# Thirty throwaway products ahead of each attention, and scores issued before maxima

## The edit

Thirty products of the bf16 identity with a mask, 128x128 by 512 columns, go into the score buffers ahead of the first step of each attention; nothing reads them. In each half unit the scores are issued ahead of the maxima, where they came after them; the values stay last.

```diff
         AHEAD = 3
+        WARM = 30
...
+                    for i in range(WARM):
+                        nc.tensor.matmul(sT[i % 3][:, :], ident_b[:, :], mask_k[:, :].unsqueeze(1).to_broadcast([P, TPC, P]), start=True, stop=True)
                     for s in steps:
                         early, late = halves(s)
...
-                        hiding = maxima(early)
                         if s.unit is not None:
                             scores(s.unit, 0)
+                        hiding = maxima(early)
                         if hiding is not None:
                             hide_in_max(*hiding)
...
-                        hiding = maxima(late)
                         if s.unit is not None:
                             scores(s.unit, 1)
+                        hiding = maxima(late)
                         if hiding is not None:
                             hide_in_max(*hiding)
```

## The program it belongs to

```python
h = layernorm(x) * (1 + ca) + sa
x = x + ga * attn_1(h)                 # causal softmax attention, 16 heads of 16, rope
h = layernorm(x) * (1 + cb) + sb
x = x + gb * ffn(h)
# attn:  softmax(mask(q @ k.T / 4)) @ v, then the output projection
# ffn(x): x = x + attn_2(rmsnorm(x)) (4 key heads); x = x + sum_e comb[:, e] * (silu(x@w1[e]) * (x@w3[e])) @ w2[e]
```

## The kernel as it stood

| | |
|---|---|
| median of 3 runs | 4437.02 us (4429.37 to 4444.41) |
| profiled execution | 4427.57 us, span 4425.8 us |
| PE busy | 4215.2 us (95%) |
| DVE busy | 3215.9 us (73%) |
| ACT busy | 2759.1 us (62%) |
| row maxima on DVE (L716) | 2304 of 1136 ns, 2580.4 us |
| exponentials on ACT (L702) | 4608 of 560 ns, 2328.1 us |
| mean granted PE clock | 0.941 of full |
| first transfer of the first attention issued at | 190.46 us |

### One profiled run, no edit

The page is one execution under the profiler, slowest core; times in us unless marked ns, Lnnn a source line. Parts: engine busy times, 40 slices in busy tenths (PEclk is TensorE's granted clock), DMA queues, the critical chain, the costliest instruction groups (busy, mean ns, idle before and its releaser), DMA issues. The chain is left out here.

```text
span 4425.8 us, 99922 instructions
## 1 busy us (share of the span) xinstructions
PE 4215.2 (95%) x41582; PEld 2381.2 (54%) x41582; DVE 3215.9 (73%) x3528; ACT 2759.1 (62%) x5362; POOL 451.8 (10%) x350
## 2 busy tenths in 40 slices
PE   6799999999999999579999999999999979999999
PEld 4544444444444444454444444444444578888887
DVE  6688989989999981678998998999998042222233
ACT  2237887887888886223788788788888633333322
POOL 4300000000000000430000000000000023333332
PEclk8858999999999999775999999999999979999999
DMA  4400010001000000530000000000000110000001
GB/s 151 129 23 16 9 31 17 16 23 38 12 20 5 9 13 28 184 102 18 12 7 24 13 13 20 24 12 12 5 9 13 37 32 13 11 11 14 15 29 43
DMA packets 93873, 134.20 MB, mean 30 GB/s; under 512 B 15921, under 2 KB 51633, under 8 KB 93490
## 3 DMA queue, kind: packets, MB, share of 16 engines
q1 hardware_dynamic: 92338, 127.08, 9.6%
q10 hardware_dynamic: 1152, 1.57, 0.2%
HBM read 87.31 MB, written 39.85 MB: 29 GB/s over the span
## 5 line engine op out<-in xcount | busy, mean ns | idle before, releaser
L702 ACT ACTIVATE att_prob<-att_sT 128x512 f32<-128x512 f32 (+3 forms) x4608 | 2328.1, 560 | 729.6 <-PE att_sT L789 396.2
L716 DVE TENSOR_REDUCE att_part_max<-att_maxi 128x2 f32<-128x1024 f32 (+3 forms) x2304 | 2580.4, 1136 | 244.0 <-PE att_maxi L780 199.2
L818 PE MATMUL att_o_acc<-att_prob,store 128*17 128x256 f32 (+1 forms) x17408 | 1353.5, 385 | 2.8 <-ACT att_o_sb L693 1.1
L766 PE MATMUL att_maxi<-att_K,att_Q 48*128 48x512 f32 (+3 forms) x4608 | 1156.0, 503 | 61.4 <-DMA att_Q<-q_dram 34.5
L803 PE MATMUL att_sT<-att_Q,att_K 50*128 50x512 f32 (+3 forms) x4608 | 979.8, 398 | 1.5 <-ACT att_prob L702 1.5
L766 PEld LDWEIGHTS att_maxi<-att_K,att_Q 48*128 48x128 f32 x4608 | 451.9, 193 | 979.2 <-issue 727.0
L803 PEld LDWEIGHTS att_sT<-att_Q,att_K 50*128 50x128 f32 x4608 | 631.8, 191 | 86.6 <-ACT att_prob L702 45.2
L1210 DVE TENSOR_TENSOR moe_h<-moe_gated,moe_ps 128x512 f32<-128x512 f32 x192 | 132.2, 689 | 570.9 <-ACT moe_gated L1173 570.0
L818 PEld LDWEIGHTS att_o_acc<-att_prob,store 128*17 128x17 f32 x17408 | 315.3, 97 | 429.3 <-issue 218.6
L1173 ACT ACTIVATE moe_gated<-moe_ps 128x512 f32<-128x512 f32 x192 | 115.0, 599 | 396.1 <-PE moe_ps L1241 396.1
L890 POOL COPY out_As<-tok_a 128x1024 f32 x16 | 16.6, 1042 | 3149.0 <-PEq L947 3117.3
(11 more groups left out here) (134 smaller groups left out, 2810.2 us busy)
## 6 DMA issues: line engine op xcount, KB each, us to landing
att_Q<-q_dram SPq DMA_DIRECT2D x360, 64.0 KB, 2.4
q_dram<-qkv_parts SPq DMA_DIRECT2D x32, 512.0 KB, 3.2
att_K<-k_dram SPq DMA_DIRECT2D x192, 64.0 KB, 2.4
k_dram<-qkv_parts SPq DMA_DIRECT2D x16, 512.0 KB, 2.7
moe_raw<-w_all SPq DMA_DIRECT2D x24, 288.0 KB, 2.8
att_K<-k_dram SPq DMA_DIRECT2D x192, 32.0 KB, 1.9
qkv_xb<-x SPq DMA_DIRECT2D x8, 512.0 KB, 4.2
qkv_cos<-rope SPq DMA_DIRECT2D x8, 512.0 KB, 4.3
```

What stands on the lines that cost most here:

```text
L702: nc.scalar.activation(prob[:, u % NPROB, h, off:CHUNK], sT[q % 3][:, off:CHUNK], ACT.Exp, scale=DH ** -0.5).then_inc(exp_done, 1)
L716: nc.vector.reduce_max(part_max[n % 2][:, :, p, j, sb], tile[:, :, 0:width], AX.X).then_inc(taken, 1)
L766: mm = nc.tensor.matmul(maxi[ring % 2][:, half, 0:width], Q[rows, n % NQ, p, j * P:(j + 1) * P], K[rows, g % 2, p % KP, sb * CHUNK:sb * CH ...
L818: mm = nc.tensor.matmul(o_acc[32 * h:32 * h + DH + 1, a:b], V[:, kb, g * GROUP + h if MHA else g, :], prob[:, u % NPROB, h, a:b], start=u ...
```

## Timing with the edit

The kernel now needs 1.2% more time.

The changed kernel took 4491.16 us (median of 6 runs, 4472.84 to 4525.97), against 4439.55 us before (6 runs, 4424.18 to 4449.77). The ratio is 1.0122, with a 95% interval of 1.0094 to 1.015: slower by about 52 us.

The account below looks back on a forecast made before the run. PE was taken to bound steady attention, and DVE what a full clock could return. Zero for the order and 9 us returned by the products gave about 4428 us, range 4392 to 4448.

Parts of the forecast that it names:

- sets the pace: Steady part of attention: PE takes 1.23 us a half unit, against 1.14 us on DVE and 1.12 us on ACT.
- the wait for Q: Before the first attention: about 8.5 us of PE idle time hides the thirty products, else some 4 us in each attention.
- The full clock that they brought: At the beginnings of both attentions, about 160 us at half clock before: most of a full clock's return was not expected.
- the order was priced at zero: Attention's half units: scores ahead of maxima hardly changes what follows what on PE, so zero cost.
- both buffers have slack: Attention's half units: the reason given, with nearly equal product shapes, for pricing the new order at zero.
- The way that was named for slower: Scores behind values start 15 ns later than maxima did: 2304 half units pay 35 us, giving 4472 us; slower 0.14.
- the return of the products: Beginnings of both attentions: the clock raised by the thirty products returns 9 us, about a fifth of the bound.
- a bound of 42 us: Beginnings of both attentions: DVE, busy 4.33 of 5 us, limits a full clock's return to 13% of 316 us.

## Afterwards

### Why the prediction was wrong

**The steps that held.** In the steady part of attention TensorE (PE) sets the pace, and the new order costs nothing there: a half unit (one pair of heads) of scores, maxima and values took 1.22 to 1.23 us, as one of maxima, scores and values had. The prediction set 1.14 us for VectorE (DVE) and 1.12 us for ScalarE (ACT) against it. Both are means that mix in the narrower products of the diagonal; full-width ones are listed with 1.23 us, and with 0.60 us for each of two exponentials. Yet full row maxima with their data at hand start 1.13 us apart, so DVE's slack of about a tenth of a microsecond was right, though not by that reading. The thirty products hid in the wait for Q: they took 9.19 us, estimated at 8.5 to 13. The full clock that they brought did not last: it was 1.00 by 198 us and 0.50 again by 206, with PE busy 2.64 of the last 4 us and DVE 3.82.

**The step that failed: the order was priced at zero, because "both buffers have slack".** That was read from rows of the middle of a block and carried to the whole. It isn't so where one block of 512 queries gives way to the next, and there are 64 blocks. At that border PE's half units are short (1.15 us, diagonal) against DVE's 1.13, and DVE has the scaling of the finished block besides. ACT gets the scores of the diagonal late, after their mask products, so that they hold their buffers longer. So DVE has no slack at the border, and what counts is what stands ahead of its next maxima product in PE's queue. With maxima first, DVE passed a border without a listed gap. With scores first, it stood idle for 0.27, 0.43 and 0.39 us at the same one, and most blocks lost 0.7 to 1.1 us each, whatever their length. This is the main cause: the order alone, without the products, took 4492.95 us (ratio 1.0118); the products alone 4433.8 us (1.0002); and with the old order kept in only the first seven units of each block, 4442.88 us (1.0017).

**What the order does at the border.** A score that waits for a buffer which ACT still has to read holds back the maxima behind it. With maxima first, the maxima products fill that time. Over the first seven units of a block, the second scores of the pairs started late by a median of 0.38 us a block with maxima first and 1.66 us with scores first. With ACT's exponentials cut short at the border in both orders, this became 0.06 and 0.74 us, and the order's price fell from 52 us to somewhere between 22 and 32: the wait became shorter and did not go, as ACT itself waits for the diagonal's mask products. The price followed the wait (0.84 us a block for 1.28 us more of it, 0.40 for 0.68). That all of the price comes from this wait is likely by these numbers and not shown.

**The way that was named for slower.** It priced 15 ns in each of 2304 half units at 35 us. That gave the right sign and two thirds of the size, by a mechanism that the runs refute: most half units had the new order at a ratio of 1.0017 once the borders were spared. So the near hit is luck.

**The clock.** Some 9 us were forecast as the return of the products, a fifth of a bound of 42 us. With the products alone the ratio was 1.0002 (0.9979 to 1.0024), so a return of 9 us is just at the edge of what the runs allow, and none at all fits them better. That term was a small one; had it been exact, the prediction would have been wrong all the same.

**What stays open.** The profiled execution after is 68.2 us longer than that of before, and 20.1 us of this are two blocks near the end of the second attention that ran at half clock. Five shorter drops of the clock, of 3 to 10 us, lie in blocks that lost 1.7 to 4.2 us. The time of these drops is not in the cause above. The other 54 of the 63 intervals between blocks add to 32.7 us; at that rate all 63 would make about 38, so some of the 52 us between the two medians may be such drops. The late drop came near the end of both attentions with the scores first and no products, and near the end of the first with the old order kept at the borders. It came in none of the three profiles with maxima first throughout, nor with scores first and ACT's exponentials cut. Whether the order favours it, or the chip does it by chance, these runs don't tell.

### What to carry to other kernels

In an in-order queue that feeds two other engines, put first the work for the engine that has no slack in that stretch, and look for the stretch in which each engine is the slow one; a steady middle says nothing of the borders. A list of idle stretches can miss a wait: here the second of two products waited while the first was still listed as running, so compare the starts as well. A cheap way to find a loss that is spread thin is to cut both traces at an event that each block has once and to compare the lengths: a loss that doesn't grow with the block lies at its border. And ask of a clock raised ahead of a stretch how long it will last there: here it fell within 7 us of the burst's end and the time did not change.

### What the runs showed of the hardware

The granted clock does not follow the busy time that a page lists. Before, in the first attention, PE stayed at 0.50 (1.2 GHz) for the 95 us from 260 to 355 us while it is listed busy for 94.84 us of them. And after, near the end of the second attention, it fell from 1.00 to 0.50 with PE listed busy 9.75 of 10 us:

```profile
3500.00:3510.00 10.00, 9.75 (x92) 3.93 (x92) 0.68 (x2) 7.91 (x16) 0.00 (x0) 0.82 0.01 2
3510.00:3520.00 10.00, 10.00 (x60) 2.48 (x60) 0.00 (x0) 6.27 (x13) 0.00 (x0) 0.50 0.00 0
```

The Trainium skill, page "TensorE: Matmul & The Clock Gate", section "What's actually happening", says that the half rate is the default and that activity releases it. The thirty products agree: the clock was 0.50 from 190 to 194 us, as they began, and 1.00 from 198 to 202 us. The long stretch at 0.50 with PE listed as busy is not explained by it.
